# No barriers between stages, norms in alternating pairs of tiles, results in two PSUM banks

## The chip, the cores and the metric

The kernel runs on the 8 cores of one Trainium2 chip. A core has five engines with queues of their own: TensorE (PE in the profile, its weight loads PEld), VectorE (DVE), ScalarE (ACT), GpSimd (POOL) and SyncE (SP), which issues the transfers. They meet over semaphores. SBUF is the working memory; TensorE writes into the eight banks of PSUM. The metric is the time in microseconds (us) of one execution on the slowest core.

## The reference

Four sequences of 512 tokens with 128 features go through eight sublayers. Each of them is a sandwich of norms with a residual; at the end the last one's output is normed and added. In short:

```python
for sublayer in (diff_attention, gated_ffn, band_attention, shared_expert_ffn,
                 linear_attention, expert_ffn, causal_attention, local_transformer):
    x = x + layernorm(sublayer(layernorm(x)))
```

where `layernorm(x)` is `(x - mean) / sqrt(var + 1e-5)` over the features. The last sublayer is itself a transformer of six layers with attention in windows of 32 tokens.

## The kernel before

Two cores work on one sequence. Both compute the first seven sublayers for all 512 tokens, as four tiles of 128 tokens (`TILES`), each with the tokens on the partitions; for the local transformer `narrow_and_norm` picks three tiles (`WORK`), the early three or the late three by core. `build` goes through the sublayers in order: a norm, then the sublayer, then the semaphores of the sublayer are cleared, and then an `all_engine_barrier` (L2070). Norm and sublayer are each a `Block`, at whose end all engines meet too (L119 behind `norm`, L174 behind `narrow_and_norm`).

`norm` takes the result y of the sublayer before, in PSUM bank 6 (`core.y_ps`, all four tiles of 128 columns) or in SBUF (`core.y`). On VectorE: `row_statistics` (L86 bn_stats of four tiles, drain, L89 bn_aggr of four), then the wait for `rstd`, which ScalarE forms in `inverse_deviation` (L95 Ln, drain, L97 Exp); `add_normed` (L104) forms x1 = x + y * rstd and L105 the row's shift mean * rstd, that is still to be taken off; the statistics of x1, once more the answer of ScalarE, and L132 the normed xn. The shift does not matter to the second norm, so POOL takes it off later (L140) to get the new x. TensorE turns the four tiles of xn (L148), ScalarE copies them in two halves to `xnT` (L158). From there each sublayer's TensorE program takes its input. The order inside an engine's queue is that of the program; the engines wait for each other with counted semaphores.

The first stage's SP program is `load_later`: it queues the weights of all later sublayers (L2035, L2041, L2046, L2047). The first `Block` of `build` queues x, the first tables and the first weights. Differential attention begins with the projection L344, of which ScalarE takes squares (L388), and ends with the projection L370 into `core.y_ps`; the gated FFN first converts its weights on VectorE (L491), then multiplies (L501), and ends with L507; band attention begins with L549 and ends with L603 on VectorE; the shared experts begin with L644 and end with L683 on VectorE; linear attention begins with three memsets on POOL (L735, L737, L739), for which TensorE waits before L749, and ends with L823 into `core.y_ps`; the experts begin with the routing product L1000 and end with L1070 on VectorE; causal attention begins with L1208 and a memset on POOL (L1157), which then forms qz (L1163) from the query copy, and ends with L1234 into `core.y_ps`. The local transformer's ScalarE program loads its table (L1791), and again at the head of its loop (L1796), before `take_x` (L1708). `final_residual` norms z, adds and stores it.

## Time and profile before

| | |
|---|---|
| median of three runs | 828.0 us (827.07 to 828.9) |
| profiled execution | 824.25 us |
| spans of its cores | 812.6 to 821.8 us |
| span of core 3, of which all rows here are | 821.8 us, mean granted clock 0.904 |
| busy on the profile's page (span 821.2 us) | PE 657.2, DVE 495.6, ACT 375.6, POOL 220.4 us |
| local transformer, from its first matmul to its last z | 388.3 to 815.0 us |
| stages before it, with their norms | 388 us |

Times in the rows are microseconds from the start of the span. In the timeline every line is one instruction or a run of like ones: start, time from the first's start to the last's end, engine, line of the kernel, operation, output and inputs with shapes, count, and in brackets how long the engine had been idle and what ended that. A granted clock of 1.00 is 2.4 GHz, 0.50 is 1.2 GHz.

### The profile page before, as it was taken

The page shows a single profiled execution, that of the slowest core. Times are in us where ns is not written, and L with a number is a line of the kernel's source. Part 1 is how long each engine was busy: PE and PEld are TensorE (multiplying, and loading weights), DVE is VectorE, ACT ScalarE, POOL GpSimd, SP SyncE. Part 2 cuts the span into 40 slices and gives each one's busy share as a digit, 9 for nine tenths or more (in the row PEclk, how much of TensorE's full clock was granted, in tenths as well). Part 3 has the DMA queues.
Part 4 walks back from the last instruction along what each step waited for, and adds up shares of the span by engine and source line. Part 5 has one row for each costly group of instructions (what it writes and reads, how often), then busy time and mean ns, then how long its engine had stood idle before and what let it go on. Part 6 is the DMA issues. An engine that isn't in the chain of part 4 may idle for free. (4 is left out here: it accounts for less than half of the span.)

```text
span 821.2 us, 20549 instructions; the slowest of 8 cores (812.6 to 821.8 us)
## 1 busy us (share of the span) xinstructions
PE 657.2 (80%) x8490; PEld 450.9 (55%) x8490; DVE 495.6 (60%) x1096; ACT 375.6 (46%) x686; POOL 220.4 (27%) x189
## 2 busy tenths in 40 slices
PE   4965542999859959993569798899989899899873
PEld 2333331888845636661236566666656666666673
DVE  4453444555545456765457677777767777777832
ACT  4642322544223236552235355555555555555532
POOL 3001112000010032100345445325445444444400
PEclk8777775999979979997689899999999999999986
DMA  6960000000000000000001302303221230310100
GB/s 187 331 221 1 0 0 1 2 1 1 1 1 0 1 0 1 2 1 1 0 20 28 108 22 85 108 21 80 72 63 28 85 102 20 91 24 15 28 15 10
DMA packets 9307, 36.53 MB, mean 44 GB/s; under 512 B 2048, under 2 KB 2560, under 8 KB 7296
## 3 DMA queue, kind: packets, MB, share of 16 engines
q1 hardware_dynamic: 9216, 35.24, 14.6%
q8 instruction: 67, 1.10, 0.6%
q14 instruction: 24, 0.20, 0.1%
HBM read 26.38 MB, written 0.20 MB: 32 GB/s over the span
## 5 line engine op out<-in xcount | busy, mean ns | idle before, releaser
L1474 POOL TENSOR_TENSOR lt_qb<-lt_qa,lt_qb 128x1024 f32<-128x1024 f32 x36 | 84.9, 2358 | 182.3 <-DVE lt_qb L1839 182.3
L1530 PE MATMUL ps<-w_layer,lt_xT 128*128 128x512 f32 x144 | 79.5, 661 | 5.2 <-ACT lt_xT L1708 4.3
L140 POOL TENSOR_SCALAR x<-x,shift 128x128 f32<-128x128 f32 x24 | 14.1, 603 | 257.1 <-DVE mv L89 257.1
L1479 POOL TENSOR_TENSOR lt_rot<-lt_qb,lt_rr 128x1024 f32<-128x1024 f32 x36 | 68.4, 1901 | 34.3 <-ACT lt_rr L228 30.7
L1819 DVE TENSOR_REDUCE lt_ss<-lt_sq 128x16 f32<-128x1024 f32 x36 | 43.7, 1215 | 37.9 <-ACT lt_sq L1715 37.9
L1715 ACT ACTIVATE lt_sq<-ps 128x1024 f32<-128x1024 f32 x36 | 36.9, 1025 | 61.7 <-PE ps L1530 61.7
L1540 PE MATMUL ps<-tables,lt_rot 128*128 128x128 f32 x288 | 41.1, 288 | 16.8 <-POOL lt_rot L1479 16.8
L1540 PEld LDWEIGHTS ps<-tables,lt_rot 128*128 128x128 f32 x288 | 34.4, 149 | 32.4 <-POOL lt_rot L1479 29.9
L148 PE MATMUL ps<-tables,xn 128*128 128x128 f32 x28 | 9.0, 465 | 53.0 <-DVE xn L132 53.0
L1839 DVE TENSOR_TENSOR lt_qb<-ps,lt_rope 128x512 f32<-128x512 f32 x72 | 46.0, 681 | 0.0
L1174 PE MATMUL ps<-ca_kT,ca_qz 128*128 128x384 f32 (+3 forms) x128 | 44.1, 448 | 0.9 <-POOL ca_qz L1163 0.9
L1836 DVE TENSOR_TENSOR lt_qa<-ps,lt_rope 128x1024 f32<-128x1024 f32 x36 | 43.9, 1220 | 0.0
L1246 ACT ACTIVATE ca_pr<-ps,ca_top 128x512 f32<-128x512 f32 (+3 forms) x64 | 31.2, 527 | 25.4 <-DVE ca_top L1271 24.8
L1552 PE MATMUL ps<-w_layer,lt_xT 128*64 128x512 f32 x144 | 41.3, 656 | 1.8 <-DVE lt_qT L1387 1.8
L1271 DVE TENSOR_REDUCE ca_top<-ps 128x1 f32<-128x512 f32 (+3 forms) x64 | 29.1, 486 | 21.5 <-PE ps L1177 20.7
L1584 PE MATMUL ps<-lt_kT,lt_qT 64*32 64x64 f32 (+1 forms) x2688 | 35.2, 217 | 8.5 <-issue 7.7
L1633 PE MATMUL ps<-w_layer,lt_attT 128*128 128x128 f32 x288 | 36.8, 281 | 5.4 <-ACT lt_attT L1760 5.4
L1633 PEld LDWEIGHTS ps<-w_layer,lt_attT 128*128 128x128 f32 x288 | 33.6, 192 | 9.4 <-ACT lt_attT L1760 9.4
L1584 PEld LDWEIGHTS ps<-lt_kT,lt_qT 64*32 64x32 f32 x2688 | 29.0, 106 | 17.8 <-issue 16.6
L1530 PEld LDWEIGHTS ps<-w_layer,lt_xT 128*128 128x128 f32 x144 | 25.8, 209 | 22.2 <-issue 14.5
L148 PEld LDWEIGHTS ps<-tables,xn 128*128 128x128 f32 x28 | 5.1, 182 | 56.4 <-DVE xn L132 48.2
L1610 PE MATMUL ps<-lt_vals,lt_prT 64*32 64x64 f32 x2304 | 32.0, 225 | 4.0 <-issue 4.0
(279 smaller groups left out, 1544.6 us busy)
## 6 DMA issues: line engine op xcount, KB each, us to landing
w_layer<-in_layers SPq DMA_DIRECT2D x6, 1600.0 KB, 9.0
w_layer<-in_layers SPq DMA_DIRECT2D x6, 1152.0 KB, 6.9
lt_vals<-lt_vals SPq DMA_DIRECT2D x36, 128.0 KB
lt_vals<-lt_vals SPq DMA_DIRECT2D x60, 64.0 KB
w_sublayer<-in_weights SPq DMA_DIRECT2D x1, 3076.0 KB, 27.4
w_sublayer<-in_weights SPq DMA_DIRECT2D x1, 2560.0 KB, 19.7
tables<-in_tables SPq DMA_DIRECT2D x1, 1681.0 KB, 11.6
w_sublayer<-in_weights SPq DMA_DIRECT2D x1, 576.0 KB, 5.3
```

Source lines behind the costliest of these rows:

```text
L1174: pe.matmul(ps[:, c, col:col + (t + 1) * P], qz[:, 2 * (pair % 2) + h, t * P:(t + 1) * P], kT[:, 0:(t + 1) * P], start=True, stop=False, s ...
L1474: pool.tensor_tensor(qb[:, c], qa[:, c], qb[:, c], ALU.add)
L1479: pool.tensor_tensor(rot[:, c].rearrange(heads, c=HD), qb[:, c].rearrange(heads, c=HD), rr[:, c].unsqueeze(2).broadcast_to([P, HEADS, HD]) ...
L1530: last = pe.matmul(ps[:, a, :], turned_input(n), weights(n).qkv[:, a * BANK:(a + 1) * BANK], start=True, stop=True)
L1540: last = pe.transpose(ps[:, 2 * c + p // 4, (p % 4) * P:(p % 4 + 1) * P], rot[:, c, p * P:(p + 1) * P], core.ident[:])
L1552: last = pe.matmul(ps[64 * odd:64 * odd + 64, pair, :], turned_input(n)[:, KEYS * pair:KEYS * (pair + 1)], weights(n).qkv[:, 2 * INNER + o ...
L1584: last = pe.matmul(ps[own:own + WIN, 4 + odd, p * KEYS + at:p * KEYS + at + keys.stop - keys.start], qT[h, n % 2, p, own:own + WIN], kT[h, ...
L1633: last = pe.matmul(ps[:, 6, 0:D], attT[:, p], weights(n).wo[:, p, :], start=(p == 0), stop=(p == PAIRS - 1))
L1715: act.activation(sq[:, c], ps[:, 2 * c:2 * c + 2, :].rearrange(flat), ACT.Square).then_inc((S.q_squared, S.k_squared)[c], 1)
L1819: dve.tensor_reduce(ss[:, c], sq[:, c].rearrange(heads, c=HD), AX_X, ALU.add)
L1836: dve.tensor_tensor(qa[:, c].rearrange(heads, c=HD), src, r[:, 2 * c, t].unsqueeze(1).broadcast_to([P, HEADS, HD]), ALU.mult)
L1839: last = dve.tensor_tensor(qb[:, c].rearrange(heads, c=HD)[:, :, a], src[:, :, o], r[:, 2 * c + 1, t, a].unsqueeze(1).broadcast_to([P, HEA ...
```

## The change

All `Block`s and all barriers go. `Stage` stands in for a block and only writes each program at the end of its engine's queue, so an engine that is done with one stage goes on to the next part. What the barrier ensured is now ensured by semaphores: `xnT_ready` (TensorE waits for the first half of xnT, or for both), `x_ready` (x is updated before it is read and written again), `zn_ready` (z is there), `constants_set`, and one for each sublayer's result, for which the next norm waits through `Result.wait`. In `norm` the four tiles are worked on as two pairs, `HALVES`, in turn: statistics of both pairs, then residual and statistics of the first, the same of the second, then xn of the first and of the second. ScalarE answers pair by pair. The results of differential attention, gated FFN and causal attention lie in banks 6 and 7 (`core.y_halves`), two tiles in each, with an increment for every tile; linear attention keeps one bank. The transposes of the norm go to banks 4 and 5. Semaphores are cleared once, by POOL in causal attention, those of the sublayers before; the local transformer's SP program waits until that is done. `narrow_and_norm` and `final_residual` are changed in the same way.

```diff
+class Stage:
...
+    def vector(self, program):
+        program(self.nc.vector)
...
 def row_statistics(core, dve, src, tiles, done):
 
-    for t in range(tiles):
-        dve.bn_stats(core.bn[:, t], src[:, t])
+    for t in tiles:
+        dve.bn_stats(core.bn[:, t], src(t))
     dve.drain()
-    for t in range(tiles):
+    for t in tiles:
         last = dve.bn_aggr(core.mv[:, t], core.bn[:, t])
     last.then_inc(done, 1)
 
 
 def inverse_deviation(core, act, tiles):
 
-    act.activation(core.logs[:, 0:tiles], core.mv[:, 0:tiles, 1], ACT.Ln, bias=core.ln_eps[:])
+    a, b = tiles[0], tiles[-1] + 1
+    act.activation(core.logs[:, a:b], core.mv[:, a:b, 1], ACT.Ln, bias=core.ln_eps[:])
     act.drain()
-    return act.activation(core.rstd[:, 0:tiles], core.logs[:, 0:tiles], ACT.Exp, scale=-0.5)
-
-
-def add_normed(core, dve, src, sems, turn):
-
-    dve.wait_ge(sems.rstd_ready, turn + 1)
-    for t in range(TILES):
-        dve.scalar_tensor_tensor(out=core.x1[:, t], in0=src[:, t], scalar=core.rstd[:, t:t + 1], in1=core.x[:, t], op0=ALU.mult, op1=ALU.add)
-    dve.tensor_tensor(core.shift[:], core.mv[:, :, 0], core.rstd[:], ALU.mult)
+    return act.activation(core.rstd[:, a:b], core.logs[:, a:b], ACT.Exp, scale=-0.5)
+
+
+def add_normed(core, dve, src, tiles):
+
+    a, b = tiles[0], tiles[-1] + 1
+    for t in tiles:
+        dve.scalar_tensor_tensor(out=core.x1[:, t], in0=src(t), scalar=core.rstd[:, t:t + 1], in1=core.x[:, t], op0=ALU.mult, op1=ALU.add)
+    dve.tensor_tensor(core.shift[:, a:b], core.mv[:, a:b, 0], core.rstd[:, a:b], ALU.mult)
     dve.drain()
 
 
...
+    block = core.stage
+
+    @block.vector
+    def _(dve):
+        x1, turn = core.x, t0
+        if result is None:
+            dve.wait_ge(core.x_loaded, 16)
+        else:
+            for pair in HALVES:
+                result.wait(dve, pair[-1])
+                row_statistics(core, dve, result.tile, pair, sems.var_ready)
+            if c0 > 1:
+                dve.wait_ge(sems.x_ready, c0 - 1)
+            x1 = core.x1
+        for pair in HALVES:
+            if result is not None:
+                turn += 1
+                dve.wait_ge(sems.rstd_ready, turn)
+                add_normed(core, dve, result.tile, pair)
+            row_statistics(core, dve, lambda t: x1[:, t], pair, sems.var_ready)
+        for pair in HALVES:
+            turn += 1
+            dve.wait_ge(sems.rstd_ready, turn)
+            for t in pair:
+                dve.tensor_scalar(core.xn[:, t], x1[:, t], core.mv[:, t, 0:1], core.rstd[:, t:t + 1], ALU.subtract, ALU.mult).then_inc(sems.xn_ready, 1)
+
+    @block.gpsimd
+    def _(pool):
+        if result is not None:
+
+            pool.wait_ge(sems.var_ready, t0 + 4)
             for t in range(TILES):
-                dve.tensor_scalar(core.xn[:, t], x1[:, t], core.mv[:, t, 0:1], core.rstd[:, t:t + 1], ALU.subtract, ALU.mult).then_inc(sems.xn_ready, 1)
-
-        @block.gpsimd
-        def _(pool):
-            if src is not None:
-
-                pool.wait_ge(sems.var_ready, t0 + 2)
-                for t in range(TILES):
-                    pool.tensor_scalar(core.x[:, t], core.x1[:, t], core.shift[:, t:t + 1], None, ALU.subtract)
-
-        @block.tensor
-        def _(pe):
-            if src is None:
-                pe.wait_ge(core.tables_loaded[0], 16)
-            for t in range(TILES):
-                pe.wait_ge(sems.xn_ready, c0 * TILES + t + 1)
-                pe.transpose(core.ps[:, t // 2, (t % 2) * P:(t % 2 + 1) * P], core.xn[:, t], core.ident[:]).then_inc(sems.turned, 1)
-
-        @block.scalar
-        def _(act):
-            act.preload_act_table_set(LN_EXP)
-            for turn in range(t0, sems.turns):
-                act.wait_ge(sems.var_ready, turn + 1)
-                inverse_deviation(core, act, TILES).then_inc(sems.rstd_ready, 1)
-            for half in range(2):
-                act.wait_ge(sems.turned, c0 * TILES + 2 * half + 2)
-                act.copy(core.xnT[:, half * 2 * P:(half + 1) * 2 * P], core.ps[:, half, 0:2 * P])
-
-
-def narrow_and_norm(core, src):
+                last = pool.tensor_scalar(core.x[:, t], core.x1[:, t], core.shift[:, t:t + 1], None, ALU.subtract)
+            last.then_inc(sems.x_ready, 1)
+
+    @block.tensor
+    def _(pe):
+        if result is None:
+            pe.wait_ge(core.tables_loaded[0], 16)
+        for t in range(TILES):
+            pe.wait_ge(sems.xn_ready, c0 * TILES + t + 1)
+            pe.transpose(core.ps[:, 4 + t // 2, (t % 2) * P:(t % 2 + 1) * P], core.xn[:, t], core.ident[:]).then_inc(sems.turned, 1)
+
+    @block.scalar
+    def _(act):
+        act.preload_act_table_set(LN_EXP)
+        if result is None:
+            act.wait_ge(core.constants_set, 1)
+        for turn in range(t0, sems.turns):
+            act.wait_ge(sems.var_ready, turn + 1)
+            inverse_deviation(core, act, HALVES[turn % 2]).then_inc(sems.rstd_ready, 1)
+        for half in range(2):
+            act.wait_ge(sems.turned, c0 * TILES + 2 * half + 2)
+            act.copy(core.xnT[:, half * 2 * P:(half + 1) * 2 * P], core.ps[:, 4 + half, 0:2 * P]).then_inc(sems.xnT_ready, 1)
+
+
+def input_here(core, pe, half):
+
+    pe.wait_ge(core.norm.xnT_ready, 2 * (core.norm.calls - 1) + half + 1)
+
+
...
+def narrow_and_norm(core, result):
...
+    def _(dve):
+        for pair in HALVES:
+            result.wait(dve, pair[-1])
+            row_statistics(core, dve, result.tile, pair, sems.var_ready)
+        dve.wait_ge(sems.x_ready, c0 - 1)
+        for i, pair in enumerate(HALVES):
+            dve.wait_ge(sems.rstd_ready, t0 + i + 1)
+            add_normed(core, dve, result.tile, pair)
+        for t in range(TILES):
+            dve.tensor_scalar(core.x[:, t], core.x1[:, t], core.shift[:, t:t + 1], None, ALU.subtract)
...
+        dve.wait_ge(sems.rstd_ready, t0 + 3)
+        for u in range(WORK):
+            last = dve.tensor_scalar(core.z[:, u], core.xw[:, u], core.mv[:, u, 0:1], core.rstd[:, u:u + 1], ALU.subtract, ALU.mult)
+        last.then_inc(sems.zn_ready, 1)
...
-                last = pe.matmul(core.y_ps[:, t], attT[:, t * P:(t + 1) * P], w.wT[:, 3 * P:4 * P], start=True, stop=True)
-            last.then_inc(S.y_psum, 1)
+                pe.matmul(core.y_halves(t), attT[:, t * P:(t + 1) * P], w.wT[:, 3 * P:4 * P], start=True, stop=True).then_inc(S.y_psum, 1)
...
+    def wait(dve, t):
+        dve.wait_ge(S.y_psum, t + 1)
+    return Result(core.y_halves, wait)
...
 def gated_ffn(core, w):
...
         def _(pe):
+            input_here(core, pe, 1)
...
-                    last = pe.matmul(core.y_ps[:, t], hid[:, c, t * P:(t + 1) * P], wf[:, 2, c], start=(c == 0), stop=(c == CHUNKS - 1))
-            last.then_inc(S.down_psum, 1)
+                    last = pe.matmul(core.y_halves(t), hid[:, c, t * P:(t + 1) * P], wf[:, 2, c], start=(c == 0), stop=(c == CHUNKS - 1))
+                last.then_inc(S.down_psum, 1)
...
 def shared_expert_ffn(core, w):
...
             for t in range(TILES):
+                if t % 2 == 0:
+                    input_here(core, pe, t // 2)
                 last = pe.matmul(ps[:, t, 0:2 * P + E1], core.xnT[:, t * P:(t + 1) * P], w.mats, start=True, stop=True)
             last.then_inc(S.products_ready, 1)
...
 def causal_attention(core, w):
...
+            core.clear_earlier()
+            pool.drain()
             pool.memset(vals[:], 1.0).then_inc(S.ones_set, 1)
...
 def local_transformer(core, w):
...
+            core.after_clearing(sync)
+            sync.drain()
...
+            pool.wait_ge(core.norm.zn_ready, 1)
             pool.memset(vals[:, :, 0], 0.0).then_inc(S.zeroed, 1)
...
+            pe.wait_ge(core.norm.zn_ready, 1)
             for n in range(STEPS + 3):
...
         core.y_ps = core.ps[:, 6].rearrange("p (t d) -> p t d", d=D)
+        core.y_halves = lambda t: core.ps[:, 6 + t // 2, t % 2 * D:(t % 2 + 1) * D]
...
         for k, sublayer in enumerate(SUBLAYERS):
             (narrow_and_norm if k == 7 else norm)(core, result)
-            sublayer(core, weights[k])
-            if k < 7:
-                result = core.y_ps if IN_PSUM[k] else core.y
-            nc.clear_and_free_semaphores(used)
-            used.clear()
-            nc.all_engine_barrier()
+            earlier = list(used)
+
+            def clear_earlier():
+                nc.clear_and_free_semaphores(earlier)
+            core.clear_earlier = clear_earlier
+            result = sublayer(core, weights[k])
```

## Rows read from the trace of the kernel before

**Rows 1.** Timeline, first boundary: start us, us busy, engine, line, operation [idle before]
```profile
56.91 2.07 PE L370 MATMUL ps<-w_sublayer,da_attT 128*128 128x128 f32 x8 [0.67 <-ACT da_attT L405]
...
59.88 0.89 DVE L86 BATCH_NORM_STATS2 bn<-ps 128x6 f32<-128x128 f32 x4 [4.82 <-PEq L2070]
60.85 0.38 DVE L89 BATCH_NORM_AGGREGATE mv<-bn 128x2 f32<-128x6 f32 x4
61.26 0.30 ACT L95 ACTIVATE logs<-mv,ln_eps 128x4 f32<-128x4 f32 x1
...
61.87 1.13 DVE L104 SCALAR_TENSOR_TENSOR x<-ps,rstd,x 128x128 f32<-128x128 f32 x4 [0.64 <-ACT rstd L97]
...
63.15 0.87 DVE L86 BATCH_NORM_STATS2 bn<-x 128x6 f32<-128x128 f32 x4
...
65.11 1.32 DVE L132 TENSOR_SCALAR xn<-x,mv,rstd 128x128 f32<-128x128 f32 x4 [0.64 <-ACT rstd L97]
...
65.65 1.31 PE L148 MATMUL ps<-tables,xn 128*128 128x128 f32 x4 [6.67 <-DVE xn L132]
...
67.00 0.37 ACT L158 COPY xnT<-ps 128x256 f32<-128x256 f32 x1 [0.21 <-PE ps L148]
...
68.08 7.99 PE L501 MATMUL ps<-xnT,gf_wf 128*128 128x512 f32 x12 [1.12 <-DVE gf_wf L491]
```

**Rows 2.** Timeline, the end
```profile
814.75 0.29 DVE L1923 TENSOR_TENSOR z<-ps,lt_zb 128x128 f32<-128x128 f32 x1 [1.74 <-PE ps L1673]
...
816.09 0.68 DVE L86 BATCH_NORM_STATS2 bn<-z 128x6 f32<-128x128 f32 x3 [1.05 <-PEq L2070]
816.85 0.31 DVE L89 BATCH_NORM_AGGREGATE mv<-bn 128x2 f32<-128x6 f32 x3
817.35 0.30 ACT L95 ACTIVATE logs<-mv,ln_eps 128x3 f32<-128x3 f32 x1
```

**Rows 3.** Timeline, into the shared experts
```profile
115.38 1.31 DVE L132 TENSOR_SCALAR xn<-x,mv,rstd 128x128 f32<-128x128 f32 x4 [0.64 <-ACT rstd L97]
...
117.92 3.58 PE L644 MATMUL ps<-w_sublayer,xnT 128*128 128x263 f32 x8 [0.70 <-PEq L119]
```

**Rows 4.** Timeline, first norm and stage
```profile
5.49 1.11 DVE L132 TENSOR_SCALAR xn<-x,mv,rstd 128x128 f32<-128x128 f32 x4 [0.65 <-ACT rstd L97]
...
9.56 0.39 ACT L388 ACTIVATE da_sq<-ps 128x256 f32<-128x256 f32 x1 [0.26 <-PE ps L344]
```

**Rows 5.** Timeline, into linear attention
```profile
132.56 2.34 POOL L140 TENSOR_SCALAR x<-x,shift 128x128 f32<-128x128 f32 x4 [15.39 <-DVE mv L89]
...
135.61 0.94 POOL L735 MEMSET la_qz<- 64x1024 f32 x1 [0.71 <-POOLq L119]
...
138.81 2.04 PE L749 MATMUL ps<-xnT,w_sublayer 128*128 128x512 f32 x2 [3.86 <-POOL la_vals L739]
```

**Rows 6.** Timeline, into the local transformer, ScalarE
```profile
386.90 0.20 ACT L97 ACTIVATE rstd<-logs 128x3 f32<-128x3 f32 x1
...
389.55 1.28 ACT L1796 ACT_TABLE_LOAD   x1
...
390.84 0.27 ACT L1708 COPY lt_xT<-ps 128x128 f32<-128x128 f32 x1
```

**Rows 7.** Windows: stretch, us, busy by engine, granted clock, DMA
```profile
83.00:84.00 1.00, 0.00 (x0) 0.00 (x0) 0.77 (x3) 0.20 (x1) 0.00 (x0) 0.77 0.00 0
93.00:94.00 1.00, 1.00 (x7) 1.00 (x7) 0.51 (x1) 0.00 (x0) 0.00 (x0) 0.61 0.00 0
94.00:95.00 1.00, 1.00 (x5) 0.52 (x5) 0.00 (x0) 0.59 (x1) 0.00 (x0) 1.00 0.00 0
```

**Rows 8.** Timeline of SP, then DMA issues: size, us from issue to landing
```profile
7.79 0.80 SPq L2035 DMA_DIRECT2D w_sublayer<-in_weights  x2
...
w_sublayer<-in_weights SPq DMA_DIRECT2D x1, 264.0 KB, 4.6
...
w_sublayer<-in_weights SPq DMA_DIRECT2D x1, 256.0 KB, 27.2
```

185 lines of the change are left out of this document (105 added, 80 removed).

## The prediction

> **What bounds the kernel now.** I read the waits around one norm first, instruction by instruction in order of time, because a stage can't start before the norm in front of it has ended and nothing of the next stage runs beside it: each of the eight stages and the eight norms lie in series, so that what a boundary saves comes off the whole. All numbers are of core 3. The timeline of the first boundary [rows 1] shows it. The projection on TensorE ends at 56.91 + 2.07 = 58.98, the first `bn_stats` starts at 59.88: 0.90 us in which no engine computes, at a barrier. Then a chain on VectorE and ScalarE runs to xn (65.11), TensorE turns the four tiles, ScalarE copies them out until 67.37, and the next stage's matmul starts at 68.08. So 9.1 us pass between two stages, and the other inner boundaries repeat it. Inside the stages nothing is edited, so I carry their lengths over unchanged.
>
> **The change part by part.** I take four terms. "Before" is what the rows show, "after" is built of the same durations.
>
> **A, the barrier in front of a norm, eight times.** First and last of the eight: 0.90 [rows 1] and 814.75 + 0.29 = 815.04 to 816.09, that is 1.05 [rows 2]; the six between show 0.74 to 0.87, the eight sum up to 6.80. What stays is the semaphore itself: from `bn_aggr` to the Ln on ScalarE it is 61.26 - 61.23 = 0.03 [rows 1], and between two instructions of VectorE with a drain 0.08 (59.88 + 0.89 = 60.77 to 60.85). Taking 0.03 for PSUM results and 0.08 for SBUF ones, about 0.47 stay and 6.33 go. At the last one ScalarE's table load, which started behind the barrier, makes Ln wait from 816.85 + 0.31 = 817.16 to 817.35 [rows 2]; issued at once behind the last Gelu it is over by then, so 0.19 less a hop of 0.03 more: A = 6.5. At the other boundaries the load (1.28) is covered today by bn_stats and bn_aggr (1.35); afterwards it is issued as soon as ScalarE has done its last piece of the stage, and the last projection covers it. Were that cover gone, it would cost up to 1.28 once.
>
> **B, the pairs.** First the durations. Three bn_stats take 0.68 and four 0.89 [rows 1, 2], so one more costs 0.2 and two take 0.49; three bn_aggr take 0.31, four 0.38, so two take 0.24. With the drain (0.08) and the hop to the next instruction (0.03) the statistics of a pair cost 0.84, of four tiles 1.35 + 0.03. The residual addition with the shift and its drain goes from 61.87 to 63.15, 1.28 [rows 1]; less two pitches of 0.27 a pair costs 0.74. ScalarE's answer (Ln, drain, Exp and both hops) takes 61.87 - 61.23 = 0.64. Before, with four tiles at once: 1.35 + 0.64 + 1.28 + 1.32 (bn_stats from SBUF) + 0.64 = 5.23 from the first bn_stats to xn, and the rows agree (65.11 - 59.88). After: 0.84 + 0.84 + 2 x (0.74 + 0.84) = 4.84, and 0.03 for the last hop: 4.87. Every answer of 0.64 falls beside the other pair's work of at least 0.74, so all of ScalarE's waiting (1.28) is covered; but the split adds two drains, two fill times and some hops, which eat 0.9 of it. The second pair's last rstd comes 0.67 after its statistics and VectorE is by then 0.66 into the first pair's xn: no wait, but no reserve either. Gain 0.36 a norm, at five of the six full norms 1.8. In front of linear attention the chain ends otherwise (C below), and there what counts is the last statistics: 4.89 after y instead of 5.36 - 0.69 by A = 4.67, 0.2 lost. The first norm, of x alone, gives 0.29 (two rounds of 0.84 instead of 1.32 + 0.65), the narrow one 0.1. B = 2.0.
>
> **The early pair.** Three results now lie as pairs in two banks with a semaphore for each tile (differential attention, gated FFN, causal attention). Their first pair's statistics run while TensorE still writes the second pair: the last projection takes 2.07 for four tiles [rows 1], so the first pair is there 1.0 before the end and its 0.84 are hidden fully; the same for the gated one (2.92 for four tiles); for causal attention the projection takes 1.16, half of it 0.6. Sum 0.84 + 0.84 + 0.6 = 2.3. Band attention, the shared experts and the experts write y by VectorE itself, whose queue holds the norm behind all of them, so their pairs start no earlier. The new increments per tile: I find no row with the cost of one, since all of them lie beside other work; the distance of the transposes, each with an increment, is set by xn. I take zero; the upper bound is one hop of 0.03 at each of three ends, 0.1. The Trainium skill speaks against this edit: "TensorE: Matmul & The Clock Gate", section "The cost: per-tile semaphore tail", lets every increment lengthen the end of a row of matmuls by 26.3 ns. That would be, as an estimate from the page, 9 x 0.026 = 0.24 us, and the sum below would be 15.4 instead of 15.6. No row of before shows the tail.
>
> **C, behind the norm.** The stage's matmuls start when xnT is there, not when all engines have met. With the whole xnT: in rows 1 the copy ends at 67.37, 2.26 after xn began; in front of the shared experts [rows 3] xn to the first matmul is 117.92 - 115.38 = 2.54, and so it is at four boundaries. With a hop of 0.03 to 0.05 instead: 2.29, gain 0.25 at band and at causal attention. The gated stage was also held by its weight conversion on VectorE, which moves from behind the barrier to right behind xn: 68.08 - 65.11 = 2.97 [rows 1] becomes 2.29, 0.68. Where the first half is enough (shared experts, experts), TensorE goes from its fourth transpose (65.11 + 1.85, [rows 1]) straight on: 1.87 instead of 2.54, twice 0.67; the second half is copied 0.4 later, long before tile 2 is wanted. In the first stage ScalarE limits it: its table load follows the second copy, so the first square, 9.56 - 5.49 = 4.07 after xn [rows 4], comes 3.62 after it: 0.45. In front of linear attention POOL holds TensorE [rows 5]: x is updated from 132.56 for 2.34, the barrier ends at 135.61, three memsets run to 138.71, the matmul starts at 138.81. They follow at once now: 0.68, with the memsets still the last to arrive (xnT is 3.4 earlier). At the local transformer [rows 6] ScalarE loads the table twice behind a barrier, from its rstd at 387.10 to 390.84, while z and the first turned input are ready before. Now both loads start at 387.13 and take 2.57: take_x 1.1 earlier. C = 2 x 0.25 + 0.68 + 2 x 0.67 + 0.45 + 0.68 + 1.1 = 4.8.
>
> **Clearing the semaphores** moves from every boundary to POOL, in causal attention, between the x update and the memset of vals. Bounds: nothing, or what a whole barrier with its clearing took, 0.9. POOL's memset ends 1.0 before the query copy that it must wait for, and the next stage starts 1.4 earlier; up to 0.4 may show in qz, which is wanted 2 us later. I take zero. The new waits on xnT, zn_ready, x_ready and ones_set are for things long done, or the dependence already counted. The loads of later weights are now queued on SP at once behind the first stage's weights; zero, see the rivals.
>
> **The sum** is 6.5 + 2.0 + 2.3 + 4.8 = 15.6 us. The profiled execution took 824.25 us (span of core 3 821.8 and 2.4 around it); 808.6 after the change. It lies 3.75 under the median of the three runs, 828.0; with the same gain the median becomes 812.4.
>
> **TensorE's clock** is the unknown in it. In the norms TensorE idles and its clock falls to 1.2 GHz (0.77 in the stretch from 83 us, 0.50 behind it) and is back at 2.4 GHz only within the stage (0.61 from 93 us, 1.00 behind it) [rows 7], 4.7 us after the stage's first matmul at 89.03. Over the stages this takes 3.1 to 6.2 us. Work there runs at half speed, so were the rise as late as the latest in all six TensorE stages, 6 x 0.75 = 4.5 us would be lost, and as much won in the best case. The idle time shrinks from 6.7 to about 4.6; the clock fell 2.7 to 3.8 us after the last matmul, so it should still fall each time. I take no net effect and keep 4 us to either side as bounds.
>
> **The rivals.** Forecast: all four terms arrive, 812.4 (809 to 816), chance 0.68. Rival 1, the pairs give nothing: what ScalarE's covered waits bring is eaten by fixed costs and the early pair waits anyway; 15.6 - 2.0 - 2.3 = 11.3, so 816.7. For it speaks the reserve of 0.01 at the last rstd, against it that the durations are rows. Chance 0.15. Rival 2, the clock stays up through shorter gaps or rises earlier: then 5 to 8 us of half-speed work are saved on top, about 806. The idle of 4.6 against a fall after at most 3.8 speaks against it. Chance 0.12. Rival 3, slower: removing the first barrier lets SP queue all later weights (they start at 7.79 today, [rows 8]) behind the first 264 KB, needed by TensorE at 6.9. Today these land 4.6 after their issue; a block of 256 KB that shared the queue with megabytes took 27.2 [rows 8]. If the transfers share the engines evenly instead of in order, the first stage starts at 1.65 + 27.2 = 28.9, 22 later, and the time is 834. It decides from a landing after 22.5 us on. In between lies a milder form that costs what it delays. Against it: that block was issued last and landed last, which looks like order, not sharing. Chance 0.03. Rival 4, the change doesn't do what it says, for instance because an engine waits in its queue on something of the stage before: then 826 to 828, chance 0.02.
>
> **How the numbers follow.** Range: from 808.0, the forecast with the clock's bound, to 818.0, rival 1 with some of the clock's loss; it leaves out most of rivals 2 to 4. A difference of 0.2% (1.7 us) is what can be told from none. Faster by more: forecast, rivals 1 and 2, 0.95; within 0.2%: 0.02; slower: 0.03.
>
> **What would show it.** In the profile after: bn_stats starting before the end of the last projection at two boundaries; the distance of the first SBUF bn_stats to xn near 4.8 and no idle time before the residual additions; the transposes and the stage's first matmul without a gap at shared experts and experts; POOL's memsets directly behind the x update; take_x 2.6 us behind the rstd; the local transformer as long as before. Wrong would be: VectorE idling for rstd, w_sublayer of 264 KB landing later than 7 us, a stage whose length changes by more than its clock explains.

## The result, and the profile after

The changed kernel is faster by more than the forecast's range allowed: ratio to the kernel before 0.9742 (95% interval 0.9707 to 0.9778). On a median of 828.07 us beside it that is 806.7 us and a gain of 21.4 us (18.4 to 24.3), where 15.6 had been forecast and 808.0 was the low end. Its executions took 804.12, 805.55 and 812.81 us; a fourth of 853.9, in which the cores of both dies ran at a lower clock, is left out, as such executions are of every ratio below. The first of them is the profiled one: 804.12 us, spans of the cores 795.2 to 802.8 us, so 20.1 us less than the profiled 824.25 of before.

The busy time hardly moved, as it should where only waiting is taken out. From the page of after, busy us by engine, with its span:

```profile
span 802.8 us, 20315 instructions; the slowest of 8 cores (795.2 to 802.8 us)
...
PE 657.9 (82%) x8472; PEld 450.9 (56%) x8490; DVE 495.2 (62%) x1103; ACT 381.9 (48%) x714; POOL 221.1 (28%) x189
```

PE has 657.9 where before had 657.2, DVE 495.2 for 495.6. Only ACT has more, 381.9 for 375.6: it answers the norms 30 times instead of 16, each time with a Ln of 0.30 and an Exp of 0.20. So the difference has to be in the waits. The first boundary in the timeline of after, core 3 (columns as in [rows 1]):

```profile
55.23 2.07 PE L426 MATMUL ps<-w_sublayer,da_attT 128*128 128x128 f32 x8 [0.68 <-ACT da_attT L460]
56.49 0.50 DVE L112 BATCH_NORM_STATS2 bn<-ps 128x6 f32<-128x128 f32 x2 [2.65 <-PE ps L426]
57.06 0.25 DVE L115 BATCH_NORM_AGGREGATE mv<-bn 128x2 f32<-128x6 f32 x2
57.34 0.50 DVE L112 BATCH_NORM_STATS2 bn<-ps 128x6 f32<-128x128 f32 x2
...
57.91 0.25 DVE L115 BATCH_NORM_AGGREGATE mv<-bn 128x2 f32<-128x6 f32 x2
58.08 0.58 DVE L131 SCALAR_TENSOR_TENSOR x<-ps,rstd,x 128x128 f32<-128x128 f32 x2
58.20 0.30 ACT L122 ACTIVATE logs<-mv,ln_eps 128x2 f32<-128x2 f32 x1 [0.28 <-DVE mv L115]
...
58.80 0.49 DVE L112 BATCH_NORM_STATS2 bn<-x 128x6 f32<-128x128 f32 x2
...
59.52 0.58 DVE L131 SCALAR_TENSOR_TENSOR x<-ps,rstd,x 128x128 f32<-128x128 f32 x2
...
60.96 1.32 DVE L170 TENSOR_SCALAR xn<-x,mv,rstd 128x128 f32<-128x128 f32 x4
61.14 2.84 POOL L178 TENSOR_SCALAR x<-x,shift 128x128 f32<-128x128 f32 x4 [39.44 <-DVE mv L115]
61.33 1.48 PE L187 MATMUL ps<-tables,xn 128*128 128x128 f32 x4 [4.02 <-DVE xn L170]
...
63.27 7.07 PE L561 MATMUL ps<-xnT,gf_wf 128*128 128x512 f32 x10 [0.46 <-DVE gf_wf L550]
```

The projection ends at 57.30. VectorE's first pair starts 0.81 before that, the second 0.04 behind it, and from there VectorE's rows follow each other without any bracket, that is without idle time: ScalarE's answers lie beside them. From the result's end to xn it takes 60.96 - 57.30 = 3.66, to the next stage's first matmul 5.97, where [rows 1] had 9.10.

Into the experts (there, as at the shared experts, the first half of xnT is enough), the same core; the matmul starts 1.71 after xn, against 2.54 in [rows 3]:

```profile
227.13 1.32 DVE L170 TENSOR_SCALAR xn<-x,mv,rstd 128x128 f32<-128x128 f32 x4
...
227.50 1.48 PE L187 MATMUL ps<-tables,xn 128*128 128x128 f32 x4 [4.85 <-DVE xn L170]
228.84 1.85 PE L1084 MATMUL ps<-w_sublayer,xnT 128*128 128x8 f32 x8
```

Into linear attention: xnT is complete at 125.48, and TensorE waits until 128.90 for three memsets that now follow POOL's x update at once, with x updated 2.34 long as in [rows 5].

```profile
123.09 1.46 DVE L170 TENSOR_SCALAR xn<-x,mv,rstd 128x128 f32<-128x128 f32 x4
...
123.26 2.34 POOL L178 TENSOR_SCALAR x<-x,shift 128x128 f32<-128x128 f32 x4 [13.13 <-DVE mv L115]
...
125.11 0.37 ACT L199 COPY xnT<-ps 128x256 f32<-128x256 f32 x1 [0.46 <-PE ps L187]
125.55 0.94 POOL L812 MEMSET la_qz<- 64x1024 f32 x1
...
128.90 2.04 PE L826 MATMUL ps<-xnT,w_sublayer 128*128 128x512 f32 x2 [3.83 <-POOL la_vals L816]
```

Into the local transformer, ScalarE. Both table loads follow its rstd at once, and the first copy comes 2.61 after it, as counted from [rows 6]:

```profile
370.63 0.20 ACT L124 ACTIVATE rstd<-logs 128x3 f32<-128x3 f32 x1
370.85 1.28 ACT L1893 ACT_TABLE_LOAD   x1
372.14 1.28 ACT L1898 ACT_TABLE_LOAD   x1
373.44 0.27 ACT L1810 COPY lt_xT<-ps 128x128 f32<-128x128 f32 x1
```

The end (to compare with [rows 2]): 0.09 from z to its statistics, 0.03 from these to Ln.

```profile
795.73 0.29 DVE L2025 TENSOR_TENSOR z<-ps,lt_zb 128x128 f32<-128x128 f32 x1 [1.74 <-PE ps L1774]
796.11 0.68 DVE L112 BATCH_NORM_STATS2 bn<-z 128x6 f32<-128x128 f32 x3
796.87 0.31 DVE L115 BATCH_NORM_AGGREGATE mv<-bn 128x2 f32<-128x6 f32 x3
797.21 0.30 ACT L122 ACTIVATE logs<-mv,ln_eps 128x3 f32<-128x3 f32 x1 [2.38 <-DVE mv L115]
```

TensorE's clock, windows of core 3 (columns as in [rows 7]). The gated FFN's last matmul ends at 75.62, band attention's first starts at 81.82:

```profile
77.00:78.00 1.00, 0.00 (x0) 0.00 (x0) 0.85 (x6) 0.12 (x2) 0.00 (x0) 1.00 0.00 0
78.00:79.00 1.00, 0.00 (x0) 0.00 (x0) 0.93 (x5) 0.45 (x2) 0.00 (x0) 0.80 0.00 0
...
84.00:85.00 1.00, 1.00 (x2) 0.34 (x1) 0.00 (x0) 0.49 (x1) 0.00 (x0) 0.50 0.00 0
85.00:86.00 1.00, 1.00 (x7) 0.63 (x6) 0.40 (x1) 0.00 (x0) 0.00 (x0) 0.79 0.00 0
```

It still falls in the norm, and is back at 2.4 GHz within the stage, 3.6 us after the stage's first matmul. But in the same stage it falls once more, from 92.3 to 95.7, which it did not do before; the stage took 21.4 us where before had 20.3.

The table adds up, from the timelines of all eight cores of the profiled executions, the distances from a stage's last result to the next stage's first operation (mean of the cores, us). The first operation is a matmul, in the local transformer ScalarE's first copy; the last row goes to the end of the instruction that issues the output. The forecast of the first row is to ScalarE's first square; to that the gain is 0.81, and 0.94 on the cores that did not wait for weights. The cores agree to within 0.3 everywhere but in the first row of after (3.21 to 4.14).

| from, to | before | after | gain | forecast |
|---|---|---|---|---|
| first statistics, differential attention | 4.32 | 3.39 | 0.93 | 0.74 |
| differential attention, gated FFN | 9.11 | 5.97 | 3.14 | 2.75 |
| gated FFN, band attention | 8.57 | 6.14 | 2.43 | 2.18 |
| band attention, shared experts | 8.56 | 6.12 | 2.44 | 1.74 |
| shared experts, linear attention | 11.70 | 10.30 | 1.40 | 1.15 |
| linear attention, experts | 8.66 | 6.19 | 2.47 | 1.88 |
| experts, causal attention | 8.62 | 6.99 | 1.63 | 1.39 |
| causal attention, local transformer | 11.67 | 9.02 | 2.65 | 2.64 |
| last z, issue of the output | 4.79 | 3.67 | 1.12 | 1.13 |
| sum | 76.0 | 57.8 | 18.2 | 15.6 |
| inside the stages | 736.6 | 736.0 | 0.6 | 0 |

The slowest core's span and the mean of the cores fell alike, and what lies around the slowest span fell from 824.25 - 821.8 = 2.45 to 804.12 - 802.8 = 1.32, 1.1 less. 18.2 + 0.6 + 1.1 is 19.9 of the 20.1. The 18.2 repeats (next section); the 0.6 does not: in the second profile of the changed kernel, of an execution of 808.0 us, the stages have 738.6, which is 2.0 more than before.

### The profile page after: what moved, and what is told of

It reads as the page before. It is cut to its first block, busy times and chain, and to the rows that moved or that the text cites. A ratio compares the mean times of both kernels' runs of the same rounds, so it can differ in the third digit from the quotient of the medians.

```text
span 802.8 us, 20315 instructions; the slowest of 8 cores (795.2 to 802.8 us)
## 1 busy us (share of the span) xinstructions
PE 657.9 (82%) x8472; PEld 450.9 (56%) x8490; DVE 495.2 (62%) x1103; ACT 381.9 (48%) x714; POOL 221.1 (28%) x189
## 4 chain that ended last, share of the span: by engine, by line
PE 44%; issue 19%; ACT 12%; POOL 9%; DVE 8%; POOLq 5%; DVEq 2%; ACTq 0%; DMA 0%
POOL lt_rot L1579 6%; POOLq L1575 5%; PE ps L1268 4%; PE ps L1066 4%; ACT L1886 2%; PE ps L1279 2%; PE ps L1641 2%; PE ps L1631 2%; PE ps L1734 2%; PE ps L879 2%; PE ps L857 2%; PE ps L1076 2%; ACT L1898 2%; PE ps L836 2%; PE ps L373 2%
## 5 line engine op out<-in xcount | busy, mean ns | idle before, releaser
L1641 PE MATMUL ps<-tables,lt_rot 128*128 128x128 f32 x288 | 40.2, 284 | 15.7 <-POOL lt_rot L1579 15.6
L1734 PE MATMUL ps<-w_layer,lt_attT 128*128 128x128 f32 x288 | 39.9, 296 | 5.4 <-ACT lt_attT L1862 5.4
L1734 PEld LDWEIGHTS ps<-w_layer,lt_attT 128*128 128x128 f32 x288 | 36.4, 205 | 9.8 <-ACT lt_attT L1862 9.8
L1685 PE MATMUL ps<-lt_kT,lt_qT 64*32 64x32 f32 (+1 forms) x2688 | 35.1, 215 | 5.4 <-issue 4.6
L280 ACT ACTIVATE lt_sd<-lt_sd 128x1 f32<-128x1 f32 x18 | 3.7, 203 | 71.1 <-DVE lt_sd L1995 71.1
## 6 DMA issues: line engine op xcount, KB each, us to landing
tables<-in_tables SPq DMA_DIRECT2D x1, 1681.0 KB, 13.6
```

The costliest lines, as they stand in the source:

```text
L1641: last = pe.transpose(ps[:, 2 * c + p // 4, (p % 4) * P:(p % 4 + 1) * P], rot[:, c, p * P:(p + 1) * P], core.ident[:])
L1685: last = pe.matmul(ps[own:own + WIN, 4 + odd, p * KEYS + at:p * KEYS + at + keys.stop - keys.start], qT[h, n % 2, p, own:own + WIN], kT[h, ...
L1734: last = pe.matmul(ps[:, 6, 0:D], attT[:, p], weights(n).wo[:, p, :], start=(p == 0), stop=(p == PAIRS - 1))
```

## The experiments

Each changes a few lines of the changed kernel; ratios are to the kernel before on the same chip, with 95% intervals. "Boundaries" is the sum of the nine distances of the table; for the changed kernel it is 57.8 in one profiled execution and 58.1 in the other, 58.0 in what follows.

**The changed kernel again.**

> The changed kernel once more, unedited, to get its time beside its variants on one chip and to see how far its clock phases scatter. The profile after showed the boundaries between stages 18.2 us shorter than before (mean of 8 cores) and the stages as long as before. Theory 1 (the whole gain is in the boundaries, the rest of the 21.4 us that the ratio gives is where the clock's changes fell): ratio to the kernel before 0.976 to 0.978. Theory 2 (the stages gain too, for instance by less idle time of TensorE): ratio again 0.974 or below, and stages shorter on all cores.

Ratio 0.9757 (0.9729 to 0.9784), a gain of 20.1 us on 827.04, between the two theories. Boundaries 58.1, while the stages were not shorter than before, so that theory 2 has nothing for it. What the forecast lacks is about 5 us, and it repeats.

**The barriers back**, with pairs and two banks kept:

```diff
+            if k:
+                nc.all_engine_barrier()
             (narrow_and_norm if k == 7 else norm)(core, result)
+            nc.all_engine_barrier()
...
+        nc.all_engine_barrier()
         final_residual(core, out)
```

> The changed kernel with an all-engine barrier put back ahead of and behind every norm; pairs and banks kept, semaphores still cleared once. The prediction: the terms A (6.5), C (4.8, of which the weight conversion, the memsets and the table loads come back too) and the early pair (2.3) are lost: 13.6 us slower than the changed one. A rival, that engines meet anyway through data, gives under 8.

Ratio 0.9930 (0.9903 to 0.9957); against the changed kernel 0.0173 of 827, 14.3 us, are lost. Boundaries 72.3, 14.3 more. The forecast gave A + C + the early pair, which a barrier in front of the norm takes away too, as 6.5 + 4.8 + 2.3 = 13.6. Their sum is right to within 0.7; the run does not separate them. The rival, under 8, is out.

**One group of four tiles instead of two pairs**, without barriers:

```diff
-HALVES = (range(0, 2), range(2, 4))
+HALVES = (range(0, 4),)
...
-    sems.turns += 2 if result is None else 4
+    sems.turns += 1 if result is None else 2
```

> The changed kernel with one group of four tiles in the norms instead of two pairs; no barriers, two banks and everything else kept. The prediction's prices (statistics of a pair 0.84) make the pairs worth 2.0 and the early first pair 2.3: the kernel would be 4.3 us slower than the changed one. If a pair costs what the profile after shows (0.73 to 0.75 a pair, y to xn 4.4 to 4.5 instead of 4.87), it is 6.5 to 7 us slower, with 5.2 us from the first bn_stats to xn at every boundary.

Ratio 0.9850 (0.9818 to 0.9883), 7.7 us lost with some 3.5 to either side; boundaries 65.0, 7.0 more. The forecast had B + early pair = 2.0 + 2.3 = 4.3. So this is where it fell short, by 2.7. The timeline of this kernel, core 3, first boundary:

```profile
56.85 2.07 PE L426 MATMUL ps<-w_sublayer,da_attT 128*128 128x128 f32 x8 [0.68 <-ACT da_attT L460]
58.96 0.89 DVE L112 BATCH_NORM_STATS2 bn<-ps 128x6 f32<-128x128 f32 x4 [3.96 <-PE ps L426]
...
64.18 1.32 DVE L170 TENSOR_SCALAR xn<-x,mv,rstd 128x128 f32<-128x128 f32 x4 [0.64 <-ACT rstd L124]
64.72 1.31 PE L187 MATMUL ps<-tables,xn 128*128 128x128 f32 x4 [5.79 <-DVE xn L170]
```

64.18 - 58.96 = 5.22 from the first statistics to xn, as the forecast built it for four tiles (5.23). The prices for four tiles were right; those for a pair were not. The loss is what the run's text expected from the pair prices of the profile after, 6.5 to 7.

**A drain behind each group of statistics.** In the changed kernel bn_aggr of the second pair is recorded from 57.91 to 58.16, but the addition starts at 58.08, and 57.91 + 0.25 to the next start is -0.08 where the forecast had put a hop of +0.03. The two are independent: the addition works on the other pair. If that overlap is the cause, a drain takes it away:

```diff
     last.then_inc(done, 1)
+    dve.drain()
```

> The changed kernel with a drain of VectorE behind every group of bn_aggr, so that the next group's first instruction can't begin while this one's last is still under way. Theory O (the missed 0.4 a norm is overlap: consecutive groups have nothing to do with each other, so VectorE starts the next bn_stats or addition before bn_aggr has ended): y to xn grows from 4.4 to 4.9 at each of six boundaries, 3 us in all. Theory S (shorter pair operations, no overlap): the drain adds its own 0.05 four times, 1.2 us in all.

Ratio 0.9833 (0.9807 to 0.9859), 6.3 us lost with some 3 to either side. Boundaries 62.3, 4.3 more: 0.5 to 0.8 at each of the six full norms, 3.8 together, where theory O had 3 and theory S 1.2. From its timeline, core 3:

```profile
58.88 0.50 DVE L112 BATCH_NORM_STATS2 bn<-ps 128x6 f32<-128x128 f32 x2
...
59.44 0.25 DVE L115 BATCH_NORM_AGGREGATE mv<-bn 128x2 f32<-128x6 f32 x2
...
59.78 0.61 DVE L132 SCALAR_TENSOR_TENSOR x<-ps,rstd,x 128x128 f32<-128x128 f32 x2
...
63.09 1.29 DVE L171 TENSOR_SCALAR xn<-x,mv,rstd 128x128 f32<-128x128 f32 x4
63.59 1.32 PE L188 MATMUL ps<-tables,xn 128*128 128x128 f32 x4 [4.80 <-DVE xn L171]
```

The pair's statistics now cost 59.78 - 58.88 = 0.90, in the changed kernel 58.08 - 57.34 = 0.74; the forecast's 0.84 lies between, since the added drain brings a cost of its own (0.09 instead of 0.03 at each hop). At this boundary it takes 4.30 instead of 3.66 from the result to xn, 0.64 more; four groups at 0.06 explain 0.24 of it, and 0.40 is left for the overlap. Also, the transposes start 0.50 after xn instead of 0.37. What the boundaries don't hold of the loss, about 2 us, is within the interval, and the profile has it in linear attention, which the drain doesn't touch: 96.8 instead of 93.8. On cores 0 to 5 (97.2) the granted clock was 0.50 for 11.8 us of that stage; on core 3 this is from its start at 131.9 to 135.0 and again from 220.3 to its end at 229.1, and its last projections (L901, eight matmuls) take 2.08 us there, where the same eight took 1.05 at 216.0. In the changed kernel only the start is slow, 4.3 us on core 3. With the barriers back linear attention took 96.4, with the same late fall on four cores. Why the clock fell there, with TensorE busy for 4.16 of the 5 us before, stays open.

**The first pair waits for the whole result**:

```diff
-                result.wait(dve, pair[-1])
+                result.wait(dve, TILES - 1)
```

> The changed kernel, but the norm's first pair waits until the whole result is there (all four tiles), as if the results still had one semaphore. Prediction, term early pair: 0.84 + 0.84 + 0.6 = 2.3 us slower. With the pair statistics as measured (0.73 to 0.75): 0.75 at the boundary behind differential attention, 0.75 behind the gated FFN, 0.6 behind causal attention, 2.1 in all, nothing at the others. Rival: the fine increments lengthen the projection's end by what they cost, and waiting once gives some of it back: under 1.5.

Ratio 0.9782 (0.9729 to 0.9835), which can't be told from the changed kernel. The boundaries show it: 60.3, 2.3 more, of it 0.77 behind differential attention, 0.86 behind the gated FFN and 0.45 behind causal attention. The forecast was 0.84, 0.84 and 0.6, sum 2.3. So the three places lose 2.1, as the run's text had it. The rest of the 2.3 is 0.13 at the shared experts and the scatter of the first stage's start.

**The first half is not enough**: every stage waits for the whole xnT.

```diff
-    pe.wait_ge(core.norm.xnT_ready, 2 * (core.norm.calls - 1) + half + 1)
+    pe.wait_ge(core.norm.xnT_ready, 2 * core.norm.calls)
```

> The changed kernel, but every stage waits for both halves of xnT. Prediction, part of term C: at the shared experts and the experts TensorE starts at the end of the second copy, 0.4 to 0.6 later each, about 1.0 in all; the first stage, where ScalarE's table load decides, loses nothing behind its first square. If the half start were worth nothing, because the second half's matmuls wait for the copy anyway, 0.

Ratio 0.9786 (0.9732 to 0.9840). Band attention to shared experts 6.85 instead of 6.12, linear attention to experts 6.89 instead of 6.19, the first stage's start 4.08 instead of 3.4 to 3.6 (its shortest 3.82 instead of 3.21). So a half input is worth 0.6 to 0.7 in each of the three places, more than the 0.4 to 0.6 that was expected at two, and something at the first stage, too, where its square also comes later (5.54 at the shortest instead of 5.10). That it is near the forecast's 2.54 - 1.87 = 0.67 is chance: there the half input and the missing barrier had been counted together.

**Later weights queued later**: SP waits for the first xnT before `load_later`, as a barrier made it do.

```diff
+            sync.wait_ge(core.norm.xnT_ready, 2)
             core.load_later(sync)
```

> The changed kernel, but SP queues the later weights only when the first norm's xnT is there, as late as before. Rival 3 of the prediction (the early queue delays the first transfers): the profile after shows x landing at 3.7 to 4.3 against 3.5 to 4.1 before, and on one core the first matmul 0.9 later after x than on the others; with the late queue both go back, 0.2 to 0.9 us faster on the slowest core. If the order of the queue protects them: no change.

Ratio 0.9818 (0.9734 to 0.9901), no difference that can be told. But from the first statistics to the first matmul it is 3.21 or 3.22 on all eight cores, whereas the changed kernel shows 3.21 to 4.14, and 3.21 to 4.43 in its other profile. This is the mild form of rival 3. In the timeline of core 6 of the changed kernel:

```profile
6.96 0.37 ACT L199 COPY xnT<-ps 128x256 f32<-128x256 f32 x1 [0.24 <-PE ps L187]
...
7.80 2.93 PE L400 MATMUL ps<-w_sublayer,xnT 128*128 128x384 f32 x4 [0.87 <-DMA w_sublayer<-in_weights]
```

TensorE waited 0.87 for its first weights. On some cores the later transfers do delay the 264 KB: they land at up to 7.8 and 7.9 us in the two profiles, past the 7 us that the prediction had named as a sign of being wrong, and at 6.9 at the latest in this run; before it was 5.8 to 6.3. The first matmul comes up to 1.2 later by that, 0.2 and 0.4 as a mean of the cores, far from the 22 of the full rival. In the profile of the run early below it is up to 1.7.

**A meeting of all engines at the very end**: only `final_residual` is a block again.

```diff
-    block = core.stage
+    whole = nc.Block()
+    block = whole.__enter__()
...
+    whole.__exit__(None, None, None)
```

> The changed kernel, but the final residual stands in a block of its own again, with a branch into it and a meeting of all engines at its end. The profiled executions hold 2.45 us outside the span of the slowest core before the change and 1.3 after it, though the output transfer is followed by the same work. Theory: without the last block the other engines come to the end of their programs early and only SP ends late; then this kernel has 2.4 outside the span again and is 1.1 to 1.5 us slower. Rival: the difference is in how the program is laid out or started, and this kernel has 1.3 outside.

Ratio 0.9790 (0.9736 to 0.9843). Between the execution's time and its slowest core's span lie 1.81 to 1.84 us, in all runs without the block 1.25 to 1.37. So the last block's meeting costs 0.5 that no core's span shows. The theory had more, 2.4 outside the span and 1.1 to 1.5 us lost: it took the 2.45 of the one profiled execution for typical. In the 33 executions of the kernel before that stand beside these runs it is 1.74 to 3.66, and 1.92 in the middle.

**The best version.** Two waits were left that the traces above show. At linear attention the memsets (3.1 us) are run ahead of POOL's x update, while VectorE is still in the norm; and ScalarE's first of two table loads is dropped:

```diff
+            core.result_taken(pool)
             pool.memset(qz[0:HD, :, 1], 0.0)
...
             pool.memset(vals[:], 1.0).then_inc(S.zeroed, 1)
+            core.update_x(pool)
...
-            act.preload_act_table_set(LN_EXP)
             act.wait_ge(w.loaded, 16)
```

> The changed kernel with two edits at boundaries that the pairs could not shorten: POOL's three memsets for linear attention go ahead of the x update, as soon as the first statistics show that the shared experts are done, and the local transformer's table is loaded once instead of twice. If these held the boundaries, as the prediction says: 10.3 to about 6.8 ahead of linear attention, 9.0 to 8.1 ahead of the local transformer, 4.4 us faster than the changed kernel. If TensorE was kept by something else there, less than 1.5.

> The same kernel as in the run early, run again for a ratio: its buffers' memsets stand ahead of the first norm, and ScalarE's tables are loaded once. There the boundary e3 to s4 was 6.86 us where the changed kernel has 10.30, and e6 to s7 8.11 where it has 9.02: 4.3 us together. Theory that these boundaries add up into the time: 807.0 - 4.3 = 802.7 us, ratio to the kernel before 0.970 (0.967 to 0.973). Rival, that the local transformer's own scatter (415 to 424 us by core) swallows it: 807, ratio 0.975, with the two boundaries as short as before.

Boundaries 54.1 and 53.9, 4.0 less: into linear attention 6.86 and 6.84 for 10.30, into the local transformer 8.11 for 9.02, 4.4 together and both as expected; the first stage's start, with its late weights, takes 0.4 back (3.97 and 3.87). The first series has 801.7 and 802.1 us, against 827.9; the second gives the ratio 0.9666 (0.9633 to 0.9699), so it is faster than the changed kernel (0.9757) by 0.9% (0.5 to 1.4%). Its timeline, core 3:

```profile
121.46 0.97 POOL L821 MEMSET la_vals<- 128x1040 f32 x1
...
123.09 2.44 POOL L177 TENSOR_SCALAR x<-x,shift 128x128 f32<-128x128 f32 x4 [0.66 <-DVE mv L115]
...
124.80 0.37 ACT L203 COPY xnT<-ps 128x256 f32<-128x256 f32 x1 [0.33 <-PE ps L191]
125.28 2.05 PE L832 MATMUL ps<-xnT,w_sublayer 128*128 128x512 f32 x2 [0.51 <-ACT xnT L203]
```

The first matmul waits for xnT now, not for POOL.

**Keeping TensorE busy in the norms**, to see what its clock costs: seven matmuls whose result nobody reads, in each norm but the first, on the changed kernel (warm) and on the best version (all). It adds work and takes none away.

```diff
+        def busy(count, columns):
+            for _ in range(count):
+                pe.matmul(core.ps[:, 0 if c0 == 6 else 4, 0:columns], core.ident[:], core.xnT[:, 0:columns], start=True, stop=True)
+
+        if result is not None:
+            busy(4, 256)
+            pe.wait_ge(sems.var_ready, t0 + 3)
+            busy(2, 256)
+            pe.wait_ge(sems.var_ready, t0 + 4)
+            busy(1, 128)
```

> The changed kernel, with seven idle-time matmuls added on TensorE in front of the transposes of each norm but the first (4 of 256 columns at once, 2 behind the third group of statistics, one of 128 behind the fourth); they write into a free PSUM bank, and nobody reads it. Rival 2 of the prediction in its extreme: it shows what the falls of the clock between the stages cost. If they cost what the half-speed stretches of before suggest (3.1 to 6.2 us from a stage's first matmul at half speed in six stages): stages from gated FFN to causal attention 8 to 12 us shorter together, boundaries as they are. If the clock falls in spite of these matmuls or the stages' first microseconds aren't held by TensorE: under 2, and where the clock is still low at the end of differential attention the added matmuls make the first boundary up to 1 us longer.

> The changed kernel with the idle-time matmuls and both edits of the run before (POOL's memsets ahead of the x update, the table loaded once). If the parts add up: 4.3 us of boundaries and whatever the idle-time matmuls give, 790 to 796 us, faster than both kernels.

Slower than without them, not faster: 817.2 and 817.5 us for the first, where the changed kernel has about 807, and 816.1 and 817.0 for the second, where the best version has about 802 (the kernel before took 827.9 beside them). The stages that start behind a norm did get shorter: the gated FFN took 10.1 and 9.8 us for 12.1. On the four cores whose clock kept to its two levels the six stages from the gated FFN to causal attention took 258.2 and 256.2 us together instead of some 265, 7 to 9 us less where 8 to 12 had been expected. But then linear attention took 109.1 to 109.5 on cores 2, 3, 6 and 7 of the first kernel and 107.7 to 107.8 on cores 0, 1, 4 and 5 of the second, and 92.4 to 94.4 on the other four; the changed kernel has 93.75. The windows of the first kernel show why, core 2 and then core 0:

```profile
150.00:155.00 5.00, 4.86 (x37) 4.67 (x36) 3.29 (x7) 1.18 (x2) 0.00 (x0) 0.81 0.00 0
200.00:210.00 10.00, 10.00 (x68) 9.05 (x67) 5.25 (x13) 2.15 (x4) 0.00 (x0) 0.81 0.00 0
```

```profile
150.00:155.00 5.00, 5.00 (x29) 3.79 (x28) 3.35 (x9) 3.32 (x6) 0.00 (x0) 1.00 0.00 0
200.00:210.00 10.00, 7.89 (x61) 7.11 (x59) 4.59 (x12) 1.07 (x2) 0.00 (x0) 1.00 0.00 0
```

A granted clock of 0.81 is neither of the two levels seen in the profiles of the other kernels. In the first kernel it began at 70 us, with breaks, and held without one from about 130 to 222; in the second it held from 125 to 285 us, on three of the four cores with a break at the change of stage, and the experts took 54.1 instead of 46.4 there. In each of the six other executions of these two kernels, too, two or four cores, always pairs that work on one sequence, are 10 to 60 us behind the rest at a lower mean clock. So the clock's cost in the norms is real, some 2 us in the gated FFN alone, but with extra matmuls on all cores 15 us and more were lost elsewhere.

## Why the prediction fell short, step by step

What bounds the kernel: right. The eight stages and the norms lie in series, and 18.2 of the 20.1 us that the profiled executions differ by came off the boundaries.

Term A, 6.5, and term C, 4.8: right as a sum. The barriers' return costs 14.3 us with the early pair in it, where 13.6 had been counted. The two boundaries without a full norm came out to 0.01: 2.65 for 2.64 into the local transformer, where the early pair gave 0.45 for 0.6 and the rest so much more, which is luck, and 1.12 for 1.13 at the end. That POOL's memsets would be the last to arrive in front of linear attention is what the trace shows.

The early pair, 2.3: right, 2.1 at its three places. The increments per tile, taken as zero, show no tail: the last projection takes 2.07 with four increments as with one [rows 1], and VectorE's second pair starts 0.04 after its end. The rule of the Trainium skill that was weighed there ("TensorE: Matmul & The Clock Gate", "The cost: per-tile semaphore tail") stands in a part on small matmuls packed into the array side by side, while these are whole 128x128 ones in turn; it would have made the forecast a little worse, and its tail is not to be seen in this trace.

Term B, 2.0, is the step that failed. "The statistics of a pair cost 0.84" and "a pair costs 0.74" for the addition were built by adding recorded durations, drains and hops, as if each instruction began when the one before it had ended. This holds where the next one needs the result (four tiles at once, 5.22 measured for 5.23) but not where two pairs alternate: the next group's first instruction starts 0.08 before the recorded end of the last bn_aggr. Measured, a pair's statistics take 0.72 to 0.74 in three of four places and its addition 0.72. From the result to xn this makes 3.66 instead of 4.87 - 0.84 + 0.03 = 4.06 at the first boundary, so 0.4 a norm, some 2.1 over the six full ones. The sign "the distance of the first SBUF bn_stats to xn near 4.8" did not come: from a result in SBUF to xn it is 4.36 to 4.48. The run without pairs sizes the term. Of its 7.0 us 2.1 belong to the early pair, and 4.9 are left where the forecast had 2.0, with what the first norm and the half inputs have of it. In front of band, linear and causal attention only 0.25 came on top of the forecast. For linear attention that is because POOL decides there, whose update starts 4.65 after the result instead of 4.89. At the other two the four xn last 1.46 on core 3 instead of 1.32: VectorE is early by now, and the last rstd late by 0.14. That is the "no reserve" that the text named. The "0.84" of the first pair stands in the trace (57.34 - 56.49 = 0.85), because the second pair has to wait for TensorE there. The Trainium skill has the rule that I should have weighed: "Perfetto Trace Analysis", section "Optimizing Scalar/DVE Operations", says of ScalarE and VectorE that the write-acknowledgement half of the access overhead overlaps with the next instruction. The 0.08 here agrees with the direction; the page's 60 ns of overhead on SBUF is of that size.

Half inputs, "TensorE goes from its fourth transpose straight on: 1.87": 1.71 into the experts and 1.78 into the shared experts, since the first transpose starts 0.37 after xn where [rows 1] has 0.54; 0.3 together. The distance returns to 0.50 with the drain, so it goes with the same overlap; how, no run shows.

"2.4 around it" was held constant: it fell to 1.3, of which the last block's meeting is 0.5, shown by putting it back. The other 0.6 is in the kernel before: its profiled execution, with 2.45, lay above most of its others, which have 1.92 in the middle.

TensorE's clock, no net effect: as far as the profiles go, right. The stages have 736.0 us where they had 736.6. The time that the first seven stages spend at 1.2 GHz, by the granted clock and as a mean of the cores, was 49.3 us before and 47.7 and 51.1 in the two profiles of the changed kernel. It moved within them: the clock rises 3.6 us after band attention's first matmul instead of 4.7, but falls there a second time. The local transformer alone scatters from 415 to 424 us by core in the profiles of both kernels, and to 427.7 in the second one of the changed kernel, so a net effect of one or two us would not be seen.

Rival 1 (the pairs give nothing) is refuted by the run without pairs. Rival 2 gave about the time that was measured, 806, but for a reason that did not come about: no stage lost its slow beginning. A time that fits is no evidence for its mechanism. Rival 3 exists in its mild form, up to 1.2 on some cores of these profiles; its sign, a landing later than 7 us, was there. Rival 4 is refuted by the boundaries.

Together: 15.6 + 2.1 (overlap in six norms) + 0.3 (half inputs) + 0.2 (first norm) + 1.1 (outside the span) + 0.6 (stages) = 19.9. The last two terms are no merit of the change's mechanism: 0.6 of the 1.1 belongs to the one profiled execution of before, and the 0.6 of the stages is -2.0 in the other profile. So that the sum meets the 20.1 to 0.2 is luck; the 15.6 + 2.1 + 0.3 + 0.2 = 18.2 of the boundaries repeats. The two measured gains, 21.4 (18.4 to 24.3) and 20.1 (17.9 to 22.4), both hold it. Between the 18.2 with the 0.5 of the last meeting and these gains 2.7 and 1.4 us remain. They are inside the intervals, and whether they are anything but scatter stays open.

## What to carry to other kernels

A chain of small instructions on one engine is shorter than the sum of its recorded durations wherever neighbours don't depend on each other; take prices for an alternating order from the start-to-start distances of independent neighbours, and those of a dependent chain only for a dependent chain. When barriers are taken out, ask for each engine what it now does first: here SP's early transfers held up the first weights on some cores, while POOL's and ScalarE's preparations, not the barrier, became the limit that two cheap moves removed. And don't count on filling TensorE's idle time to keep its clock up: on all eight cores it made this kernel slower.

## What the runs showed of the hardware

Two things I had not expected. VectorE begins an independent instruction about 0.08 us before the recorded end of the one before it, and a drain between them costs 0.16 us per group (0.90 for 0.74). And a granted clock of 0.81, held without a break for 92 us (about 130 to 222) in one profile and for 111 us or more (from 125 on) in the other, came over four of the eight cores, two of each die, when seven idle-time matmuls a norm were added; which four changed between the runs. The Trainium skill, "TensorE: Matmul & The Clock Gate", section "Seeing it yourself", describes a peak-current limiter that takes a die's clock to 13/16. The value agrees (13/16 is 0.81); that it takes the whole die does not, since in the first profile cores 0 and 1 were at 1.00 through that stretch while 2 and 3 of the same die were at 0.81. Which load brings it on, no run here shows: the cores that fell and those that stayed ran the same program.

A smaller one: POOL's x update takes 2.84 us where VectorE's weight conversion runs beside it, and 2.34 to 2.47 at the other boundaries; the conversion takes 1.06 there, and took 0.90 in the kernel before, where the update was over when it began.
